# Stage 1 of a four-stage kernel: 16 channels by 8 states in a slot, with one spread for two slots

### Which function is being tuned?

```python
xz = xr @ W_in.T
xp, z = jnp.split(xz, 2, axis=-1)
u = jax.nn.silu(depthwise_conv(xp, W_conv) + b_conv)
x_dbl = u @ W_xproj.T
dt_raw, Bm, Cm = x_dbl[..., :4], x_dbl[..., 4:20], x_dbl[..., 20:36]
dt = jax.nn.softplus(dt_raw @ W_dt.T + b_dt)
A = -jnp.exp(A_log)                       # 128 channels x 16 states

def step(h, inps):
    dt_t, B_t, C_t, u_t = inps
    dA = jnp.exp(dt_t[..., None] * A)
    h = h * dA + dt_t[..., None] * B_t[:, None, :] * u_t[..., None]
    y = jnp.einsum('bds,bs->bd', h, C_t)
    return (h, y)

_, ys = lax.scan(step, h0, xs)
y = (ys.transpose(1, 0, 2) + u * D_param) * jax.nn.silu(z)
return y @ W_out.T
```

### Which lines change?

A slot now holds 16 channels by 8 states. Slots go in pairs: both have the same 16 channels, and the second has the other 8 states. One spread of dt*u by matmul, at every second slot, serves a pair. The spread of dt leaves TensorE: SyncE copies 16 rows of dt, each to 8 partitions, from SBUF to SBUF by DMA into one of four buffers, again one for a pair. B and C are projected and copied in two halves of 8 states, so there are two more projections and two more copies for a group. The gather runs once for eight slots, with eight matmuls. VectorE's weighting writes to a bank of its own for even slots and in place for odd ones. The front runs two slots earlier, and its pieces have other slots. ScalarE's last exponential of the softplus writes to PSUM.

```diff
-        stateS = Z2[:, 2048:2688]
-        spread8 = [stateS[:, 128 * i:128 * i + 128] for i in range(4)]
-        gather8 = [stateS[:, 512 + 32 * i:544 + 32 * i] for i in range(4)]
+        stateS = Z2[:, 2048:2368]
+        spread16 = [stateS[:, 128 * i:128 * i + 128] for i in range(2)]
+        gather16 = [stateS[:, 256 + 32 * i:288 + 32 * i] for i in range(2)]
...
-        b_rep = [Y[:, 512 * i:512 * i + 512] for i in range(2)]
-        c_rep = [Y[:, 1024 + 512 * i:1536 + 512 * i] for i in range(2)]
+        b_rep = [[Y[:, 1024 * i + 512 * h:1024 * i + 512 * h + 512] for h in range(2)] for i in range(2)]
+        spare = [FW2[1][:, 512 * i:512 * i + 512] for i in range(3)] + [extra[:, 2048:2560]]
+        c_rep = [[spare[2 * i + h] for h in range(2)] for i in range(2)]
         hs = [Z2[:, 512 * i:512 * i + 512] for i in range(4)]
-        hc = [Z2[:, 4096 + 512 * i:4608 + 512 * i] for i in range(8)]
+        hc = [Z2[:, a:a + 512] for a in (2368, 2880, 3392)] + [Z2[:, 4096 + 512 * i:4608 + 512 * i] for i in range(8)]
...
-        U_BANKS, T_BANKS = (4, 5, 6), (2, 3)
+        U_BANKS, D_BANKS = (2, 3, 4), (5, 6)
+
+        def weighed(t):
+
+            return bank[U_BANKS[t // 2 % 3] if t % 2 else D_BANKS[t // 2 % 2]]
+
+        dt_wide = [extra[:, 512 * i:512 * i + 512] for i in range(4)]
...
-            s = t % S1
-            return s % QUAD, s // QUAD
+            group = t % S1 // 2
+            return group % QUAD, group // QUAD
+
+        AHEAD = 2
 
         def slots_of_states(slot, front):
 
             for s in range(S1):
                 front(s, 0)
+            for s in range(AHEAD):
+                front(s, 1)
             for t in range(-3, NK1 * S1 + 8):
                 slot(t)
 
-        def next_front(t):
-
-            return t // S1 + 1 if 0 <= t and t // S1 + 1 < NK1 else None
+        def front_of(t):
+
+            f, s = (t + AHEAD) // S1 + 1, (t + AHEAD) % S1
+            return (s, f) if 0 <= t and f < NK1 else None
...
+            for t in range(0, NK1 * S1, 2):
+                group = t // 2
+                if t % S1 == 0:
+                    sp.wait_ge(sg("s1dt_pool"), made("s1dt_pool", "final", t // S1 + 1))
+                if group >= 4:
+                    sp.wait_ge(sg("s1_dA"), 2 * (group - 4) + 2)
+                q, r = channels_of(t)
+                rows = dt1[t // S1 % 2][32 * q + 16 * r:32 * q + 16 * r + 16, :]
+                sp.dma_start(dt_wide[group % 4], rows.unsqueeze(1).broadcast_to([16, 8, 512])).then_inc(
+                    sg(f"s1_dt_wide{group % 4}"), 16)
...
                     if s == 0:
                         pe.wait_ge(sg("s1_staged"), 4 * f + 4)
                         if f >= 1:
-                            pe.wait_ge(sg("s1dt_act"), made("s1dt_act", "relu", f))
+                            pe.wait_ge(sg("s1_c_copied"), 2 * f)
                         mm(bank[0], W1("winx_a"), st[:, :, 3:3 + L], start=True, stop=False)
                         mm(bank[0], W1("winx_b"), st[:, :, 1:1 + L], start=False, stop=True).then_inc(
                             sg("s1_front_x"), 1)
-                    if s == 2:
+                    if s == 3:
                         pe.wait_ge(sg("s1_u"), f + 1)
-                        mm(bank[0], W1("wb"), u1[f % 3], start=True, stop=True).then_inc(sg("s1_b"), 1)
                         if f == 0:
                             pe.wait_ge(sg("s1_product_kept"), 1)
-                        if f >= 3:
-                            pe.wait_ge(sg("s1_stored"), f - 2)
-                        mm(bank[1], W1("wc"), u1[f % 3], start=True, stop=True).then_inc(sg("s1_c"), 1)
-                    if s == 3:
-                        pe.wait_ge(sg("s1_b_copied"), f + 1)
                         mm(bank[0], W1("wdtx"), u1[f % 3], start=True, stop=True).then_inc(sg("s1_dtp"), 1)
-                        pe.wait_ge(sg("s1_c_copied"), f + 1)
+                        if f >= 1:
+                            pe.wait_ge(sg("s1_z_parts"), made("s1_z_parts", "z_copied", f))
+                        mm(bank[1], W1("wb0"), u1[f % 3], start=True, stop=True).then_inc(sg("s1_b"), 1)
+                    if s == 8:
+                        pe.wait_ge(sg("s1dt_ratio"), f + 1)
+                        mm(bank[0], W1("wb1"), u1[f % 3], start=True, stop=True).then_inc(sg("s1_b"), 1)
+                    if s == 10:
+                        pe.wait_ge(sg("s1_b_copied"), 2 * f + 1)
+                        if f >= 2:
+                            pe.wait_ge(sg("s1_stored"), f - 1)
+                        mm(bank[1], W1("wc0"), u1[f % 3], start=True, stop=True).then_inc(sg("s1_c"), 1)
+                    if s == 11:
+                        pe.wait_ge(sg("s1_b_copied"), 2 * f + 2)
+                        mm(bank[0], W1("wc1"), u1[f % 3], start=True, stop=True).then_inc(sg("s1_c"), 1)
+                    if s == 12:
+                        pe.wait_ge(sg("s1_c_copied"), 2 * f + 1)
                         mm(bank[1], W1("wz"), st[:, :, 3:3 + L], start=True, stop=True).then_inc(
                             sg("s1_front_z"), 1)
 
                 def spread(out, tile, t):
                     q, r = channels_of(t)
                     h = slice(32 * q, 32 * q + 32)
-                    return mm(out, spread8[r][h, :], tile[(t // S1) % 2][h, :], start=True, stop=True,
+                    return mm(out, spread16[r][h, :], tile[(t // S1) % 2][h, :], start=True, stop=True,
                               tile_position=(32 * q, 0))
 
                 def slot(t):
 
                     k, s = t // S1, t % S1
-                    tt, tu, ta = t + 3, t + 2, t - 5
-                    if tt < NK1 * S1:
-                        if tt % S1 == 0:
-                            pe.wait_ge(sg("s1dt_pool"), made("s1dt_pool", "final", tt // S1 + 1))
-                        if tt >= 2:
-                            pe.wait_ge(sg("s1_dA"), tt - 1)
-                        spread(bank[T_BANKS[tt % 2]], dt1, tt).then_inc(sg("s1_dt_wide"), 1)
-                    if 0 <= tu < NK1 * S1:
+                    tu, ta = t + 3, t - 9
+                    if 0 <= tu < NK1 * S1 and tu % 2 == 0:
+                        group = tu // 2
                         if tu % S1 == 0:
                             pe.wait_ge(sg("s1dt_pool"), made("s1dt_pool", "ready", tu // S1 + 1))
-                        if tu >= 3:
-                            pe.wait_ge(sg("s1_h"), tu - 2)
-                        spread(bank[U_BANKS[tu % 3]], dtu, tu).then_inc(sg("s1_u_wide"), 1)
-                    if 0 <= ta < NK1 * S1 and ta % QUAD == 0:
-                        r = ta % S1 // QUAD
-                        pe.wait_ge(sg("s1_hc"), ta + QUAD)
+                        if group >= 3:
+                            pe.wait_ge(sg("s1_h"), 2 * (group - 3) + 2)
+                        spread(bank[U_BANKS[group % 3]], dtu, tu).then_inc(sg("s1_u_wide"), 1)
+                    if 0 <= ta < NK1 * S1 and ta % (2 * QUAD) == 0:
+                        r = ta % S1 // (2 * QUAD)
+                        pe.wait_ge(sg("s1_hc"), ta + 2 * QUAD)
                         if r == 0 and ta >= S1:
                             pe.wait_ge(sg("s1_total"), ta // S1)
-                        for q in range(QUAD):
-                            last = mm(bank[7][32 * q:32 * q + 32, :], gather8[r], hc[(ta + q) % 8], start=(r == 0),
-                                      stop=(r == QUAD - 1), tile_position=(0, 32 * q), skip_group_check=True)
+                        for half in range(2):
+                            for q in range(QUAD):
+                                last = mm(bank[7][32 * q:32 * q + 32, :], gather16[r], hc[(ta + 2 * q + half) % 11],
+                                          start=(r == 0 and half == 0), stop=(r == 1 and half == 1),
+                                          tile_position=(0, 32 * q), skip_group_check=True)
                         last.then_inc(sg("s1_acc"), 1)
-                    if next_front(t) is not None:
-                        front(s, next_front(t))
+                    if front_of(t) is not None:
+                        front(*front_of(t))
                     if k >= 1 and s == 7:
                         pe.wait_ge(sg("s1_gated"), k)
-                        pe.wait_ge(sg("s1_z_parts"), made("s1_z_parts", "z_copied", min(k + 2, NK1)))
+                        if k < NK1:
+                            pe.wait_ge(sg("s1_b_copied"), 2 * min(k + 1, NK1 - 1) + 1)
+                        pe.wait_ge(sg("s1_z_parts"), made("s1_z_parts", "z_copied", min(k + 1, NK1)))
                         for b in range(NB):
                             last = mm(bank[1][64 * b:64 * b + 64, 0:256], W1("wout"), yz[:, 256 * b:256 * b + 256],
                                       start=True, stop=True)
...
+                if s == 10:
+                    act.wait_ge(sg("s1_b"), 2 * f + 2)
+                    if f >= 2:
+                        act.wait_ge(sg("s1_dbu"), S1 * (f - 1))
```

(118 more changed lines are left out.)

### Where does the old version spend its time?

One profiled execution on the slowest core, in us unless ns is written; L12 is line 12 of the kernel. 1 busy time (PEld: TensorE's weight loads), 2 busy tenths in 40 slices (PEclk: granted clock), 3 DMA queues, 4 the chain that ended last, 5 costly groups with the idle time before them and its releaser, 6 DMA issues.

```text
span 2493.8 us, 59585 instructions
## 1 busy us (share of the span) xinstructions
PE 2110.6 (85%) x24808; PEld 1011.8 (41%) x24808; DVE 1559.9 (63%) x2232; ACT 1588.9 (64%) x2571; POOL 1219.1 (49%) x970
## 2 busy tenths in 40 slices
PE   4379999999999679979979979967997997996996
PEld 3122222222222235535525535534553552553553
DVE  3457667676767666557656656656655665665663
ACT  1266556565654458757857857866775775785784
POOL 0056667666666526525606625623551660662563
PEclk7567566666766689989989989988988998998997
DMA  4000000000000021022012111102102201211111
GB/s 134 0 0 1 1 1 1 1 1 1 1 1 0 1 65 39 17 65 50 18 56 48 30 55 41 37 20 59 41 14 67 49 18 56 47 30 42 40 39 35
DMA packets 95517, 75.95 MB, mean 30 GB/s; under 512 B 65936, under 2 KB 74128, under 8 KB 94864
## 3 DMA queue, kind: packets, MB, share of 16 engines
q1 hardware_dynamic: 91984, 71.75, 11.6%
q10 hardware_dynamic: 3264, 0.39, 0.1%
HBM read 25.45 MB, written 11.53 MB: 15 GB/s over the span
## 4 chain that ended last, share of the span: by engine, by line
PE 56%; issue 11%; DVE 11%; ACT 11%; POOL 10%; DMA 1%; ACTq 0%; POOLq 0%; SPq 0%; DVEq 0%
PE bank L640 10%; PE bank L709 7%; PE bank L672 6%; PE bank L721 6%; PE bank L653 5%; PE bank L539 5%; POOL Z L1088 5%; PE bank L729 5%; ACT bank L996 3%; PE bank L624 2%; DVE XP L1414 2%; PE bank L564 2%; ACT SQ L964 1%; PE bank L635 1%; ACT O L992 1%
## 5 line engine op out<-in xcount | busy, mean ns | idle before, releaser
L1126 POOL TENSOR_TENSOR SQ<-SQ,folded_weights 128x512 f32<-128x512 f32 x192 | 244.1, 1274 | 674.7 <-DVE SQ L1525 674.7
L1088 POOL TENSOR_TENSOR Z<-Z,Y 128x512 f32<-128x512 f32 x256 | 323.4, 1266 | 201.1 <-DVE Z L1354 191.8
L539 PE MATMUL bank<-SS,Z 32*128 32x512 f32 x512 | 406.8, 913 | 0.4
L1354 DVE TENSOR_TENSOR_SCAN Z<-SS,bank 128x512 f32<-128x512 f32 x256 | 310.0, 1211 | 0.0
L1345 DVE TENSOR_TENSOR bank<-Y,bank 128x512 f32<-128x512 f32 x256 | 175.9, 687 | 195.9 <-PE bank L539 195.9
L1132 POOL TENSOR_TENSOR SQ<-O,SQ 128x512 f32<-128x512 f32 x208 | 264.8, 1275 | 63.9 <-ACT O L992 35.7
L893 ACT ACTIVATE SS<-bank,small 128x504 f32<-128x504 f32 x256 | 172.6, 676 | 182.0 <-PE bank L539 111.0
L640 PE MATMUL bank<-folded_weights,work 128*64 128x128 f32 x4096 | 285.8, 284 | 0.0
L672 PE MATMUL bank<-SS,work 32*128 32x512 bf16 x1024 | 209.5, 389 | 62.3 <-ACT bank L996 45.0
L709 PE MATMUL bank<-SQ,work 128*32 128x64 f32 x8192 | 259.1, 227 | 1.2 <-POOL SQ L1126 0.8
L640 PEld LDWEIGHTS bank<-folded_weights,work 128*64 128x64 f32 x4096 | 224.8, 139 | 78.9 <-issue 78.9
(11 more groups left out here) (276 smaller groups left out, 3890.7 us busy)
## 6 DMA issues: line engine op xcount, KB each, us to landing
work<-XP SPq DMA_DIRECT2D x256, 134.0 KB, 2.4
decays_kept<-extra SPq DMA_DIRECT2D x24, 384.0 KB, 2.3
SS<-decays_kept SPq DMA_DIRECT2D x256, 24.0 KB
block_weights<-callw SPq DMA_DIRECT2D x8, 735.0 KB, 4.2
work<-decays_kept SPq DMA_DIRECT2D x240, 24.0 KB
out<-O SPq DMA_DIRECT2D x2, 1024.0 KB, 8.5
constants<-consts SPq DMA_DIRECT2D x1, 1453.5 KB, 6.2
Y<-l0w SPq DMA_DIRECT2D x1, 1156.0 KB, 10.2
```

Source lines behind the costliest of these rows:

```text
L539: return mm(out, spread8[r][h, :], tile[(t // S1) % 2][h, :], start=True, stop=True, tile_position=(32 * q, 0))
L1088: g.tensor_tensor(hc[t_ % 8], hs[t_ % 4], c_rep[k % 2], ALU.mult).then_inc(sg("s1_hc"), 1)
L1126: g.tensor_tensor(MM[u % 3], MM[u % 3], Dhalf, ALU.add).then_inc(sg("mixed"), 1)
L1354: v.tensor_tensor_scan(hs[t_ % 4], decay1[t_ % 3], bank[U_BANKS[t_ % 3]], 0.0, ALU.mult, ALU.add).then_inc(sg("s1_h"), 1)
```

### What were the times without the change?

| | |
|---|---|
| time, median of 3 (range) | 2494.46 us (2493.67 to 2498.17) |
| profiled execution, its own time | 2495.65 us |
| span in the trace | 2493.8 us |
| busy over the span: PE, DVE, ACT, POOL | 85%, 63%, 64%, 49% |
| mean granted TensorE clock | 0.833 of full speed |
| first and last scan of stage 1 begin at | 143.1 and 821.0 us |

### What happened to the run time?

The edit saved 2.9% of the run time.

The changed kernel takes 2422.92 us (2421.65 to 2424.40), against 2494.57 us: a ratio of 0.971, interval 0.9694 to 0.9727, 71.7 us less. It lies inside the range, and 18.9 us above the 2404 us that were forecast.

What follows compares the result with a forecast made beforehand. TensorE was taken to bound stage 1; after the change, VectorE's 2.02 us per slot plus imperfect interlocking gives 2.3 us, 589 us in place of 680. With other stages untouched, about 90 us less: 2404 us, range 2350 to 2455.

Steps and rivals of the forecast that it cites:

- TensorE bounds the stage; the slot goes from 2.66 to 2.3 us, about 90 us less: Stage 1: TensorE, busy 151.80 of 160 us, is the limit; the change cuts the stage from 680 to 589 us.
- The other stages are untouched: Everything outside stage 1: the change was taken to leave its time as it was.
- Three of four spreads go, 0.7 of TensorE's time is left, 1.8 us per slot: TensorE in stage 1: 180 of 240 spread records go, 256 of 421 matmul records stay; 0.7 of time was a guess.
- A sinking clock may make TensorE the limit again: TensorE in stage 1: if the granted clock sinks from 0.67 to 0.5, its 1.8 us per slot becomes about 2.4.
- VectorE needs 2.02 us per slot, and the engines won't interlock perfectly: Stage 1: VectorE's work comes to 517 us for 256 slots; imperfect overlap of engines makes a slot 2.3 us.
- the 0.3 that the sum allowed: Stage 1: room per slot between VectorE's need of 2.02 us and the forecast 2.3 us, for imperfect interlocking.
- about the same: ScalarE in stage 1: its need per slot was put at about GpSimd's 1.82 us.
- near 90%: Stage 1 after the change: three engines were expected to be busy for nearly 90% of the time.
- The copies of dt stay off the path: Stage 1: dt's DMA copies run ahead through four buffers; the contrary case had every group stalling some 6 us.

### Why was the prediction right, and where it missed?

**The main cause** of the 71.7 us is that one spread of dt*u on TensorE now serves two slots, a pair with the same channels. This shortens stage 1 by 92.6 us, from 677.9 to 585.3 us between its first scan and its last; 16 table loads of ScalarE behind the stage take some 19 us back. With the one spread issued twice for a pair, and all else as in the changed kernel, the stage took 674.5 us and the kernel 2522.2 us, no faster than the kernel before (2501.8 us on that chip). With one table load put between the stage and the layer norm the kernel took 2404.9 us; the next stage's first scan then began 63.1 us behind the last scan of stage 1, in place of 82.3 us (62.9 us before the change).

The change has another side: a spread now waits for the scan five slots back, where it was three. The kernel with the spread issued twice has this too, so it does not bring the gain by itself. Whether half the spreads would gain as much without it is not shown.

- *TensorE bounds the stage; the slot goes from 2.66 to 2.3 us, about 90 us less.* Right in size: 2.30 us and 92.6 us. But a full TensorE was not what bound. With dt's spreads left out of the kernel before, TensorE's busy time fell from 149.90 to 134.05 of 160 us, and the stage still took 678.5 us. VectorE waited for the spreads of dt*u as long as ever, 42.1 us of the 160 (41.6 before).
- *The other stages are untouched.* This step failed. The layer norm just behind stage 1 uses the table that the stage leaves. The softplus (ln and exp) came last in a group before; the tanh of z does now. So the eight logarithms and eight exponentials of the layer norm each load a table, 16 x 1.283 us = 20.5 us on the chain that sets the end. The sum put this at nothing; it accounts for the 18.9 us between 2404 and 2422.9 us. The Trainium skill, "ScalarE: Activation LUTs", Table sets, counts one load for ln followed by exp, as one set has both. The trace agrees only where that set had been loaded ahead (no load in the layer norm before); where exp's and tanh's set was active, the traced layer norm had two loads for each pair.
- *Three of four spreads go, 0.7 of TensorE's time is left, 1.8 us per slot.* The size was near: 114.86 us in 160, 1.7 us for a slot of 2.35. The reasoning by records was not. The two spreads of a slot ran at the same instant on different rows of the array, so dt's was nearly free: with it taken out of the kernel before, that one took 2487.6 us, 0.4% less. TensorE's busy time fell by 15.9 of 160 us without it, and the clock from 0.67 to 0.63; how much of that time the slower clock ate up again is not shown. The DMA copies of dt thus bring almost nothing by themselves; the pairing brought the gain. The Trainium skill, "TensorE: Matmul & The Clock Gate", Part 3, says that matmuls in distinct row groups run concurrently; the trace agrees (two started at 309.33 us and took 1.21 us each).
- *A sinking clock may make TensorE the limit again.* Half right. The mean rose from 0.67 to 0.74, but behind each of two gaps in a group it stood at 0.50, and spreads there took 2.07 us in place of 1.12.
- *VectorE needs 2.02 us per slot, and the engines won't interlock perfectly.* The need was set too high: an instruction begins about 0.1 us before the one ahead of it ends, and 123.99 busy us in 160 make 1.82 us per slot. About 0.5 us per slot are therefore waits, more than the 0.3 that the sum allowed between 2.02 and 2.3; the two errors cancelled, and that 2.3 us came out is in part luck. ScalarE was read too high as well: "about the same" as GpSimd's 1.82 us, where 95.32 of 160 us at a slot of 2.66 make 1.58 us; with the change it is 1.69 us. With the change the three engines are busy for 72 to 77% of the 160 us, not near 90%. In the group that was looked at, the waits follow gaps in which TensorE stands in order behind a piece of the front, the next group's projections and gates. Which chain holds a group of 16 slots at 37.6 us stays open: with the longer wait for the softplus taken away the kernel took 2424.7 us, as other gaps opened, and with the front's pieces ahead of the gather 2479.6 us.
- *The copies of dt stay off the path.* Right: they take 4.4 us to land, and of the 15.4 us for which the decays kept ScalarE idle, 14.5 us were for the scan.

### What carries over to other kernels?

When work is moved about, look at what state the last instruction leaves to the next stage, such as ScalarE's table: one load ahead of the layer norm here did the work of sixteen in it. Count a matmul by the time in which TensorE does nothing else, not by its record: the spreads that overlapped others here were nearly free, and taking them away gained almost nothing. In an engine that works in order, a piece that waits delays all that stands behind it: putting one piece ahead of another lengthened the stage by 46.7 us, half of what halving the spreads had gained.

### What was not expected of the hardware?

A repeat of a 32-row spread on the same rows costs far more than a spread on other rows. With three repeats for each of 128 pairs the stage grew from 585.3 to 904.6 us, 2.5 us for a pair, at a mean clock of 0.63; without the 256 spreads of dt, which ran beside others on other rows, the stage before took 678.5 us in place of 677.9. A gap of 3.92 us ahead of a matmul went with 2.07 us for it; with no gap the same matmul took 1.12 us. A table load took 1.28 us, and the activation behind it began at once (746.93 + 1.28, then 748.23).
